# Value products in two blocks a group, one ring of four PSUM banks, evenly spread new maxima, weight rounding on GpSimd, and four feed-forward half chunks inside attention

## What was changed

The value products of a group run in two places instead of three or four. PSUM banks 3, 4, 5 and 7 become one ring that holds `smax`, maxima, and the turned, projected and transposed pieces, where three banks were a ring and the fourth was kept for some pieces. `smax` of new queries loses two slots and catches up one head in each of two places, and the maxima of every group are made at the same place. ScalarE's six roundings of the first feed-forward weight go to GpSimd. Four half chunks of the feed-forward stage stand inside attention, each cut in two halves of four matmuls, and ScalarE's last eviction of attention comes after the first two `gelu`.

```diff
-ST, SM, OB, DB = 0, 3, 6, 7
+ST, OB, LB = 0, 6, 2
 RING = 3
+TURN_BANKS = (3, 4, 5, 7)
...
-WA_AT = ((2, 6), (2, 9), (3, 6), (3, 7), (3, 11), (3, 13))
...
-FF_FIRST_AT = ((SLOTS - 3, 1), (SLOTS - 2, 1), (SLOTS - 1, 1))
+FF_FIRST_AT = (148, 150, 151, 152, 154, 155, 156, 158)
...
-FF_AT = {"turn": 0, "scale": 0, "by feature 1": 1, "round 1": 1, "split 1": 1, ...
+FF_AT = {"turn": 2, "scale": 1, "by feature 1": 3, "round 1": 3, "split 1": 2, ...
...
-PV_AT = {0: (10, 12, 15, 15), 1: (9, 10, 13, 13), 2: (9, 11, 13, 13), 3: (8, 10, 11, 13), 4: (8, 9, 9, 11)}
+PV_AT = {0: (10, 10, 14, 14), 1: (9, 9, 13, 13), 2: (9, 9, 13, 13), 3: (9, 9, 13, 13), 4: (8, 8, 11, 11)}
...
 def smax_heads(i):
-    to = (i + AHEAD) // H * H
-    if to in NEW_QUERIES and i < to:
-        k = i - (to - LATE)
-        return [to + 2 * k, to + 2 * k + 1] if k >= 0 else []
-    if i in NEW_QUERIES:
-        return range(i + 2 * LATE, i + AHEAD + 1)
-    return [i + AHEAD] if i + AHEAD < SLOTS else []
+    to = i + AHEAD
+    if to in NEW_QUERIES:
+        return []
+    if to - 1 in NEW_QUERIES:
+        return [to - 1, to]
+    return [to] if to < SLOTS else []
...
 def maxima_group(i):
-    if i + 1 in NEW_QUERIES:
-        return (i + 1) // GH
-    if i % GH == 1 and i + GH - 1 < SLOTS and i + GH - 1 not in NEW_QUERIES:
+    if i % GH == 1 and i + GH - 1 < SLOTS:
         return i // GH + 1
...
     def turn_bank(*turn):
-        return SM + turn_of[turn] % RING
+        return TURN_BANKS[turn_of[turn] % len(TURN_BANKS)]
...
@@ ScalarE
-            if (p, l) in WA_AT:
-                wa_part(WA_AT.index((p, l)))
-        outputs(GROUPS - 1)
...
             gelu(0, f)
             if f:
                 round_u(0, f - 1)
+            if f == 1:
+                outputs(GROUPS - 1)
@@ GpSimd
+        def wa_round(k):
+            c, cols = k // 2, slice((k % 2) * F, (k % 2) * F + F)
+            pool.wait_ge(wa_loaded[k], 16)
+            if k == 0:
+                pool.wait_ge(o_ready, 2 * NG)
+            nc.gpsimd.tensor_copy(wah[:, c, cols], war[:, c, cols]).then_inc(wa_hi, 1)
...
         for q in range(PHASES):
             outputs_by_dma(q)
+            if q == 1:
+                wa_round(0)
+                wa_round(1)
+            if q == 2:
+                wa_rest(2)
+                wa_round(4)
...
             features_lo(1 + q)
+            if q == 2:
+                wa_round(5)
...
             if q == 1:
-                wa_part(0)
-                wa_part(1)
-            if q == 2:
-                wa_part(2)
+                wa_rest(0)
+                wa_rest(1)
+                wa_round(2)
+                wa_round(3)
```

More of the change, by code:

```diff
@@ L43 @@
 NEW_QUERIES = (2 * H, 3 * H)
-LATE = 3
 RINGS = (GH + 2, GH + 4)
@@ L48 @@
 ROWS = STACK + 1
-ST, SM, OB, DB = 0, 3, 6, 7
+ST, OB, LB = 0, 6, 2
 RING = 3
-ACC = (ST, OB)
-FB, FRING = 2, 4
+TURN_BANKS = (3, 4, 5, 7)
+ACC = ((0, 1), (OB, LB))
+FF_BANKS = (3, 4, 5, 7)
 STORED = 2
@@ L58 @@
 TILES = ["k2A", "k2B", "k2C", "qA", "kA", "qB", "kB", "qkC", "q0A", "q0B", "q0C", "q1A", "q1B", "q1C"]
-WA_LOAD_AT = ((1, 7), (1, 16), (2, 19), (3, 0), (3, 4), (3, 6))
-WA_AT = ((2, 6), (2, 9), (3, 6), (3, 7), (3, 11), (3, 13))
+WA_LOAD_AT = ((1, 9), (1, 17), (2, 13), (2, 17), (3, 1), (3, 5))
 WEIGHTS_AT = (4, 9, 17)
-WA_LO_AT = (14, 15, 19)
+WA_LO_AT = (4, 9, 13)
 WB_LOAD_AT = (10, 19)
-FF_FIRST_AT = ((SLOTS - 3, 1), (SLOTS - 2, 1), (SLOTS - 1, 1))
+FF_FIRST_AT = (148, 150, 151, 152, 154, 155, 156, 158)
 PE_AT = {"turn 2": -5, "turn 3": -1, "by feature 1": 5, "turn 4": 5, "by feature 2": 7, "project 0": 13,
@@ L76 @@
 SP_AT = {"stack A": 11, "gather": 13, "spread": 19}
-FF_AT = {"turn": 0, "scale": 0, "by feature 1": 1, "round 1": 1, "split 1": 1, "round 0": 1, "by feature 2": 2,
-         "split 2": 2, "round 2": 3, "norm": 3, "wb hi 0": 4, "project": 4, "residual": 4, "wb hi 1": 6,
-         "wb lo 0": 6, "wb lo 1": 7, "features": 13}
-PV_AT = {0: (10, 12, 15, 15), 1: (9, 10, 13, 13), 2: (9, 11, 13, 13), 3: (8, 10, 11, 13), 4: (8, 9, 9, 11)}
+FF_AT = {"turn": 2, "scale": 1, "by feature 1": 3, "round 1": 3, "split 1": 2, "round 0": 3, "by feature 2": 4,
+         "split 2": 3, "round 2": 4, "norm": 4, "wb hi 0": 5, "project": 5, "residual": 5, "wb hi 1": 7,
+         "wb lo 0": 7, "wb lo 1": 8, "features": 13}
+PV_AT = {0: (10, 10, 14, 14), 1: (9, 9, 13, 13), 2: (9, 9, 13, 13), 3: (9, 9, 13, 13), 4: (8, 8, 11, 11)}
 MAXIMA_AT = 0
@@ L388, in build_program @@
                 turns += [("turn", NG * q + g) for g in range(STORED, NG) if at == PE_AT[f"turn {g}"] and q < 3]
-                turns += [("project", q)] * (at == PE_AT["project 1"] and q < 3)
-                turns += [("features", 1 + q)] * (at == PE_AT["features 2"] and q < 3)
+                turns += [("by feature", 2 * q + c - 1) for c in (1, 2) if at == PE_AT[f"by feature {c}"]]
+                turns += [("project", HT * q + t) for t in range(HT) if at == PE_AT[f"project {t}"]]
+                turns += [("features", 2 * q + c) for c in range(2) if at == PE_AT[("features 01", "features 2")[c]]]
                 turns += [("tile", f"q{q}{w}") for w in "ABC" if at == PE_AT["tile " + w] and q < 2]
@@ L394, in turn_bank @@
     def turn_bank(*turn):
-        return SM + turn_of[turn] % RING
+        return TURN_BANKS[turn_of[turn] % len(TURN_BANKS)]
     def turn_wait(*turn):
-        n = turn_of[turn] - RING
+        n = turn_of[turn] - len(TURN_BANKS)
         if n < 0:
-            return None
+            return (v_evac, 1) if n == -1 else None
         kind, k, *qt = turns[n]
@@ L408, in turn_wait @@
             return tok_scaled, scaled_value(k)
+        if kind == "by feature":
+            return on_split[1 + k % 2], k // 2 + 1
         if kind == "project":
-            return res_done, HT * (k + 1)
+            return res_done, k + 1
         if kind == "features":
-            return whole_ready, h_value(k, DC - 1)
+            return whole_ready, h_value(1 + k // 2, 1 + k % 2)
         return sq_lo, TILES.index(k) + 1
@@ L416, in scores_bank, with half_of, by_feature_in @@
         return ST + (2 * i + pair) % RING
-    def db_half(k):
-        return ps[:, DB, k * HALF:k * HALF + HALF]
+    def half_of(bank, k):
+        return ps[:, bank, k * HALF:k * HALF + HALF]
+    def by_feature_in(q, c):
+        return half_of(turn_bank("by feature", 2 * q + c - 1), 0) if q < 3 else half_of(LB, c - 1)
     def features_in(e, c):
@@ L426, in features_in @@
         if c < DC - 1:
-            return db_half(c)
-        return ps[:, turn_bank("features", e) if e < 4 else OB, 0:HALF]
+            return half_of(turn_bank("features", 2 * (e - 1)) if e < 4 else LB, c)
+        return half_of(turn_bank("features", 2 * (e - 1) + 1) if e < 4 else OB, 0)
     def turned_in(G):
@@ L434, in turned_in @@
         n = G % NG - STORED
-        return ps[:, ACC[0] + n // 2, n % 2 * HALF:n % 2 * HALF + HALF]
+        return half_of(ACC[0][n // 2], n % 2)
     def tokens_of(c):
@@ L441, in projected_in @@
     def projected_in(q, t):
-        return ps[:, DB if t == 0 else turn_bank("project", q) if q < 3 else OB, 0:D]
+        return ps[:, turn_bank("project", HT * q + t) if q < 3 else (LB, OB)[t], 0:D]
     def tile_in(t):
         n = TILES.index(t)
-        return ps[:, (0, DB, 3, 4, 5, 0, 1, 2)[n], :] if n < 8 else ps[:, turn_bank("tile", t), 0:HALF]
+        return ps[:, (0, 7, 3, 4, 5, 0, 1, 2)[n], :] if n < 8 else ps[:, turn_bank("tile", t), 0:HALF]
     def sq_of(t, part):
@@ L461, in values_bank @@
     def values_bank(a, t):
-        return ((DB, OB, 0, 1), (2, DB, 0, 1))[a][t]
+        return ((7, OB, 0, 1), (2, OB, 0, 1))[a][t]
     def wqk_part(engine, c):
@@ L467, in ff_bank @@
     def ff_bank(k, side):
-        return FB + (2 * k + (1 - side) + 1) % FRING
+        return FF_BANKS[(2 * k + (1 - side)) % len(FF_BANKS)]
     block = es.enter_context(nc.Block())
@@ L607, in turn_back @@
             for qt in range(HT):
-                ins = nc.tensor.transpose(db_half(c - 1)[:, qt * P:qt * P + P],
+                ins = nc.tensor.transpose(by_feature_in(q, c)[:, qt * P:qt * P + P],
                                           tokens_of(c)[:, qt, :, :, :].rearrange("p k j d -> p (k j d)"), ident[:, :])
@@ L649, in _ @@
         f["w0"] = values(1, 0, f["qkC"])
-        f["w1"] = values(1, 1, f["v0"])
+        values(1, 1, f["v1"])
         maxima(0)
@@ L657, in _, with pair_of @@
         pe.wait_ge(v_evac, 2 * NT)
-        free = f["w1"]
-        def pair_of(r, f, sides=(1, 0)):
+        def pair_of(r, f, sides=(1, 0), parts=(0, 1)):
             k = MC * r + f
@@ L664, in pair_of @@
             for side in sides:
-                if f == 0:
+                if f == 0 and parts[0] == 0:
                     pe.wait_ge(*lo_done(3 + r, 1))
                     pe.wait_ge(*lo_done(3 + r, 2))
-                if k == 0:
-                    pe.wait_ge(wa_lo[0], 2 + (1 - side))
-                    pe.wait_ge(wa_lo[1], 3 - (1 - side))
```

(49 more changed lines are left out.)

## The computation

```python
def _attn(x, ctx, wq, wk, wv, wo, bo, heads):
    ...
    sim = jnp.einsum('bhid,bhjd->bhij', q, k) * scale
    a = jax.nn.softmax(sim, axis=-1)
    out = jnp.einsum('bhij,bhjd->bhid', a, v)
    ...
    return out @ wo + bo
h1 = _ln(x, n1_g, n1_b)
x = _attn(h1, h1, q1, k1, v1, o1_w, o1_b, heads) + x
h2 = _ln(x, n2_g, n2_b)
x = _attn(h2, context, q2, k2, v2, o2_w, o2_b, heads) + x
h3 = _ln(x, n3_g, n3_b)
proj = h3 @ ff_w1 + ff_b1
a, g = jnp.split(proj, 2, axis=-1)
ff = a * jax.nn.gelu(g, approximate=False) @ ff_w2 + ff_b2
return ff + x
```

## Baseline

| what | before |
|---|---|
| span of the profiled execution, all cores | 274.5 to 284.9 us |
| TensorE matmul busy | 253.3 us (89%) |
| VectorE / ScalarE / GpSimd busy | 175.6 / 163.9 / 88.6 us |
| chain that ended last, by engine | PE 79%, DVE 7%, issue 6%, ACT 3%, DMA 3% |

### Its profile

How to read it: one execution, slowest core, us unless ns; L and a number is a source line. 1 busy time by engine, 2 the same in 40 slices (tenths; PEclk the granted TensorE clock), 3 DMA queues, 4 the chain that set the end, 5 groups by cost and what they waited for, 6 DMA issues and landing times.

```text
span 284.9 us, 6573 instructions; the slowest of 8 cores (274.5 to 284.9 us)
## 1 busy us (share of the span) xinstructions
PE 253.3 (89%) x1895; PEld 176.5 (62%) x1895; DVE 175.6 (62%) x330; ACT 163.9 (58%) x310; POOL 88.6 (31%) x103
## 2 busy tenths in 40 slices
PE   0179998999999998999999999898899699999995
PEld 0167775655546574544747444565447599999994
DVE  6874567878887962968597294979900337642121
ACT  8374225888876758537487743779753555323321
POOL 7547500302310254011035911105410135743232
PEclk9999998699999999978699995999658899999999
DMA  6999905000202125100003306334140000010001
GB/s 163 279 360 300 339 1 111 3 20 23 66 1 73 42 69 148 60 19 3 2 22 100 80 1 229 93 95 135 28 149 2 0 0 2 0 42 8 2 1 46
DMA packets 12697, 22.21 MB, mean 78 GB/s; under 512 B 3656, under 2 KB 7192, under 8 KB 12664
## 3 DMA queue, kind: packets, MB, share of 16 engines
q1 hardware_dynamic: 11848, 19.57, 22.1%
q0 software_dynamic: 816, 2.23, 2.4%
HBM read 12.08 MB, written 1.74 MB: 48 GB/s over the span
## 4 chain that ended last, share of the span: by engine, by line
PE 79%; DVE 7%; issue 6%; ACT 3%; DMA 3%; SPq 0%; POOL 0%; DVEq 0%; ACTq 0%; POOLq 0%
PE ps L321 24%; PE ps L547 16%; PE ps L579 16%; PE ps L560 9%; PE ps L737 6%; DVE nm L993 4%; DMA wk2r<-wk 3%; PE ps L592 3%; PE ps L518 2%; PE ps L496 1%; PE ps L600 1%; ACT pr L812 1%; PE ps L608 1%; DVE h L973 1%; DVE h L980 1%
## 5 line engine op out<-in xcount | busy, mean ns | idle before, releaser
L993 DVE TENSOR_REDUCE nm<-ps 128x1 f32<-128x512 f32 x160 | 102.6, 684 | 33.8 <-PE ps L547 32.7
L812 ACT ACTIVATE pr<-ps 128x512 f32<-128x512 f32 x160 | 89.0, 598 | 41.5 <-PE ps L560 38.4
L547 PE MATMUL ps<-ks,qs 63*128 63x512 f32 x160 | 69.6, 486 | 3.6 <-DVE nm L993 1.9
L560 PE MATMUL ps<-qs,ks 64*128 64x256 f32 x320 | 72.2, 337 | 0.1
L560 PEld LDWEIGHTS ps<-qs,ks 64*128 64x128 f32 x320 | 49.2, 205 | 10.9 <-issue 9.8
L579 PE MATMUL ps<-pr,v 128*17 128x256 f32 x640 | 52.7, 426 | 2.7 <-ACT pr L812 2.1
L547 PEld LDWEIGHTS ps<-ks,qs 63*128 63x128 f32 x160 | 29.1, 196 | 34.0 <-issue 33.6
L321 PE MATMUL ps<-h,wah 128*128 128x256 f32 x200 | 38.9, 290 | 0.0
L321 PEld LDWEIGHTS ps<-h,wah 128*128 128x128 f32 x200 | 31.8, 197 | 1.4 <-issue 1.3
L910 ACT ACTIVATE gate<-ps,small_sb 128x256 f32<-128x256 f32 x20 | 9.4, 474 | 29.7 <-PE ps L321 29.7
L321 PE MATMUL ps<-h,wal 128*128 128x256 f32 x120 | 26.1, 287 | 0.0
(11 more groups left out here) (127 smaller groups left out, 345.2 us busy)
## 6 DMA issues: line engine op xcount, KB each, us to landing
war<-wa SPq DMA_DIRECT2D x6, 640.0 KB, 4.9
wbr<-wb SPq DMA_DIRECT2D x2, 800.0 KB, 4.7
outs<-onraw SPq DMA_DIRECT2D x8, 128.0 KB, 2.1
qs<-sq POOLq DMA_DIRECT2D x8, 128.0 KB, 2.7
wqk1r<-wqk SPq DMA_DIRECT2D x3, 320.0 KB, 9.8
qs<-sq SPq DMA_DIRECT2D x7, 128.0 KB, 2.3
ks<-sq_v SPq DMA_DIRECT2D x3, 256.0 KB, 4.8
ks<-sq_pr SPq DMA_DIRECT2D x3, 256.0 KB, 3.3
```

The costliest lines, as they stand in the source:

```text
L547: nc.tensor.matmul(ps[:, turn_bank("smax", i, qt), :], qs[rows_of(h, STACK), h // 2, toks], keys_of(p)[0][rows_of(h, STACK), h // 2, :], s ...
L560: ins = nc.tensor.matmul(ps[:, scores_bank(i, pair), (kt % 2) * HALF:(kt % 2) * HALF + HALF], keys_of(p)[0][rows_of(h, ROWS), h // 2, kt * ...
L812: nc.scalar.activation(pr_pairs[pair][:, i % ring, :, :].rearrange("p k n -> p (k n)"), ps[:, scores_bank(i, pair), :], ACT.Exp, scale=SCA ...
L993: nc.vector.tensor_reduce(nm[:, G % 2, qt, row:row + 1], ps[:, turn_bank("smax", i, qt), :], AX_X, ALU.max, negate=True).then_inc(smax_use ...
```

## A guess before measuring

TensorE, busy 89% of the span, was taken to bound the kernel. Terms of about 4, 3, 2.5 and 3.5 us summed to 13 us off 287.45 us, giving 274.5 us, range 267 to 283.

## Timing with the edit

Faster: a run takes 4.0% less time than it did.

The changed kernel took 275.83 us in the median (275.13 to 280.77, 5 runs) against 287.45 us before: the ratio is 0.960, with a 95% interval of 0.951 to 0.969, so it is faster. The forecast was 274.5 us. In some executions the cores of a whole die run slower at a lower clock; the medians here are over all runs, while ratios, their intervals and the fit further down leave such executions out.

A forecast was written before the change was run, and what follows sets the result against it.

The forecast's parts named there:

- The value blocks: In attention, merging seven pairs of eight-matmul blocks a phase, 28 in all, saves 0.15 us each, about 4 us.
- The maxima of new queries: Ahead of slots 40 and 60, spreading doubled reductions returns about 1.5 us of TensorE waits at each place, 3 us.
- The end of attention: Behind the last exponential, gelu's table and two gelus run beside the last matmuls, ending TensorE's standstill: about 2.5 us.
- The clock: Inside attention, fewer short waits keep TensorE's granted rate up: 3.5 us of the 10.4 us between two cores.
- Ring and rounding: Four shared PSUM banks were given no gain; moving ScalarE's weight rounding to GpSimd was counted as zero.
- The rival: At three phase boundaries, maxima queue behind projected and transposed pieces: about 299 us; slower by over 2% had chance 0.04.

## Afterwards

### Why the prediction came out right, and where its terms were wrong

**The main cause.** The even spread of new maxima and the two value blocks a group bring the whole gain, as far as these runs tell. Put alone into the kernel before, the spread gave 278.2 us beside 287.2 us, and both together 272.4 us beside 286.1 us; the ratios are 0.981 (0.961 to 1.000) and 0.952 (0.947 to 0.958), and that of the full change is 0.960 (0.951 to 0.969). Putting the old maxima back into the changed kernel took it from 275.8 to 291.0 us, and putting the old value blocks back took it to 286.0 us. The other parts cancel: the kernel with all but the new end of attention took 272.1 us; four half chunks in eight pieces from slot 74 on, in place of three whole ones from slot 77 on, made that 281.4 us, and the late eviction with the moved feed-forward pieces brought it to 275.8 us. In steps of the medians: -9.0 for the spread, -5.8 for the blocks, -0.3 for ring and rounding, +9.3 and -5.6, together -11.4 us. By the ratios the spread is worth about 5.5 us and the blocks 8; the kernels ran on two chips, and a single step is no surer than that.

**Two currencies.** TensorE's clock has two levels here, 2.4 and 1.2 GHz, so a core of span s and mean granted clock c spent 2 x (1 - c) x s at the lower one. Over all cores of 29 runs of eight kernels, one line fits with a scatter of 0.9 us: the span is a time at full clock, the kernel's own, plus 0.37 us for each microsecond at the lower clock. (For single kernels the slope lies between 0.27 and 0.43. The times at full clock are of the fit; no kernel ran wholly without low clock.)

| kernel | time at full clock, us | low time of the worst core, us |
|---|---|---|
| before | 269.2 | 38 |
| spread alone | 264.2 | 33 |
| spread and value blocks | 264.1 | 18 |
| changed, old end of attention | 258.7 | 23 |
| that, with the chunks | 262.9 | 42 |
| changed | 262.3 | 34 |
| changed, old value blocks (one run) | 264.0 | 48 |
| changed, old maxima | 269.7 | 53 |

**The value blocks.** The prediction counted 0.15 us for each of 28 merges, 4 us. The trace has 62 blocks before and 39 after, so 23 merges. At full clock they brought 0.1 us on top of the spread (264.2 to 264.1) and 1.7 us inside the changed kernel (264.0 to 262.3). Most of their worth goes with the clock: the worst core's low time fell from 33 to 18 us, which at 0.37 is 5.6 us, of 5.8 by the medians and 8 by the ratios. The step that failed is the price of a merge read from TensorE's rows: what a merge saves there came back as a wait. In slots 0 to 30, on two cores that each spent 6.8 us at the lower clock, the merges took TensorE's busy time from 51.0 to 49.8 us, while its waits for VectorE's maxima rose from 1.5 to 3.7 us and the stretch grew from 54.2 to 54.9 us.

**The maxima of new queries.** The prediction counted 1.5 us of waits at each of two places. The mechanism held and the term was too small: slots 30 to 40 went from 23.3 to 21.1 us and slots 50 to 60 from 21.8 to 19.6 us by the spread alone, 4.4 us in all, and cores that kept the full clock there gained as much. In the kernel before, VectorE stands without maxima in slots 33 to 36 and has six heads of them, twelve reductions, to do in the next three (its timeline on core 0: start us, us, instruction, idle before):

```profile
113.77 2.51 DVE L993 TENSOR_REDUCE nm<-ps 128x1 f32<-128x512 f32 x4 [5.52 <-PE ps L547]
...
116.97 5.21 DVE L993 TENSOR_REDUCE nm<-ps 128x1 f32<-128x512 f32 x8
```

The waits that TensorE's rows name were a poor size for this. In slots 30 to 40, on core 2 before and core 0 with the spread, both at full clock, the named waits for maxima were 0.4 and 0.7 us, and the 2.2 us came off the busy time (21.4 to 19.2 us): from the start of a `smax` product to the start of the next instruction it took 288 ns on the mean before and 109 ns with the spread, while the row of such a product, whose end is modelled, is about 455 ns long in both and covers the wait. Inside the changed kernel the old bunch cost 15 us, by the fit 7.4 us at full clock (262.3 to 269.7) and 7 us for 19 us more at the lower clock.

**The end of attention.** The prediction had 2.5 us returned by running the gelu table and two gelus beside the last value block. Here the sign was wrong: with the old end put back the changed kernel took 272.1 instead of 275.8 us. The table load does start right behind the last exponential, and the 2.12 us standstill of TensorE is gone. But TensorE then waits 1.6 us for the last weight's low term, so that only 1.3 us are won behind the last exponential (64.8 to 63.5), and one more half chunk, eight matmuls of about 1 us together at full clock, had moved ahead of it. The larger loss lies in slots 74 to 79: 20.2 us instead of 10.4. The step that failed is that the prediction put no price on what the chunks do there. By the fit they cost 4.2 us at full clock (258.7 to 262.9) and 7 us for 19 us more at the lower clock.

**The clock.** The prediction counted 3.5 us, a part of the 10.4 us between two cores of the kernel before. The worst core's low time went from 38 to 34 us, at 0.37 about 1.6 us. The term hides two large ones: the spread and the value blocks took 20 us of low time away, and the chunks gave 19 us back.

**Ring and rounding.** The prediction gave the ring no gain and feared it, and gave the rounding zero. Together they took the kernel from 272.4 to 272.1 us in the median, on two chips, so zero was about right in the total as far as these runs tell. It was not zero at full clock, 264.1 to 258.7 us by the fit, and much of it lies where no rounding stands: slots 0 to 30 went from 55.0 to 51.7 us, and slots 30 to 40, at full clock in both, from 20.8 to 18.8 us, which points to the ring. Against it stands more time at the lower clock, 18 to 23 us. The rival, maxima queuing behind the projected and transposed pieces until the kernel takes 299 us, did not happen.

So that the total was met is in good part luck, as errors cancelled: the spread and the value blocks brought 13.7 us (286.1 to 272.4), where the prediction had 10.5 us for them and the clock, and the new end of attention cost 3.7 us, where it was to win 2.5.

**What stays open.** That the chunks cost the time is shown, and by the fit most of it goes with the lower clock; why the clock stays down longer with them is not. They need not start the fall: in the changed kernel it comes before slot 74 on five of eight cores (on core 1 at 185.9 us, behind a wait of 1.48 us for maxima, where the first chunk starts at 187.1 us), and with the old end it fell at the same point, 184 to 188 us, on seven cores, and came back after 3.4 us on four. With only the spread and the value blocks no core's clock fell in slots 74 to 79, which points to ring or rounding; the two were not taken apart. Why longer value blocks keep the clock up is not shown either.

### What to carry to other kernels

Where TensorE and another engine are nearly level, spread the work that comes in bursts: six heads of maxima in three slots, at two places, cost 4.4 us where the clock was the same, and, put back into the changed kernel, 15 us, about half of it by the fit for time at the lower clock. Put the time of every core beside its granted clock before a gain is given to a cause, for the same program ran from 267.8 to 274.2 us on eight cores. Price work that is brought forward at the clock of the stage that it goes to: four half chunks of the feed-forward stage, in pieces from slot 74 on, cost 9 us in slots that ran largely at half clock.

### What the hardware showed that was not expected

TensorE can be busy without a gap in the rows and still keep the lower clock. On core 6 of the changed kernel it stayed at 0.50 for a stretch of 13 us in which the rows show no idle time (columns: stretch, its length, busy us of PE, PEld, DVE, ACT and POOL, granted clock, DMA share, GB/s):

```profile
176.00:187.00 11.00, 8.62 (x72) 4.99 (x72) 10.91 (x19) 7.67 (x17) 5.80 (x8) 0.91 0.35 102
187.00:198.00 11.00, 10.67 (x50) 7.02 (x54) 0.14 (x1) 4.27 (x8) 0.73 (x1) 0.50 0.35 100
198.00:211.00 13.00, 13.00 (x68) 7.85 (x64) 0.00 (x0) 4.33 (x9) 0.00 (x0) 0.50 0.00 0
```

The Trainium skill, "TensorE: Matmul & The Clock Gate", section "What's actually happening", says that activity releases the throttle; in these 13 us it was not released, though the rows show TensorE busy throughout, and the measurement decides. The rows' ends are modelled, so short waits may lie hidden in them. The Trainium skill, "Trainium Kernel Development and Optimization", section "Performance Expectations", calls matmul busy time a bad metric for how close a kernel is to roofline, because matmuls are pipelined; this stretch agrees, with 13.00 us busy in 68 matmuls at half clock, fewer per microsecond than the 72 in 11 us, 8.62 us of them busy, that stood ahead of the fall.

The eight cores ran one program and the same fall of the clock lasted 10 us on two of them and 27 us on two others, so the time of the slowest of eight depends on a draw as well as on the program.

GpSimd rounds a weight block nearly as fast as ScalarE: 1284 ns for 128 x 1280, where ScalarE took 1266 ns in the kernel before, while GpSimd's subtraction of the same size takes 2903 ns. The group of ScalarE before and two of GpSimd in the changed kernel (line, engine, operation, tiles, shapes, count, busy us, mean ns, idle before):

```profile
L842 ACT ACTIVATE wah<-war 128x1280 fp32r<-128x1280 f32 x6 | 7.6, 1266 | 0.0
...
L1241 POOL TENSOR_TENSOR wal<-war,wah 128x1280 fp32r<-128x1280 f32 x3 | 8.7, 2903 | 0.0
L1236 POOL CAST wah<-war 128x1280 fp32r<-128x1280 f32 x6 | 7.7, 1284 | 3.8 <-DMA war<-wa 3.8
```
